# A small GpSimd fill behind every gather, and the gathers of a slot released by an older slot

## The edit

Behind each gather GpSimd fills 16 columns of a tile that nothing reads, each time other columns; the fill is neither waited for nor signalled. The gathers of slot s wait for the pair products of slot s-4 in place of slot s-3. Slot 2, which waited for the mix of slot 0, waits for nothing, and slot 3 waits for the mix of slot 0.

```diff
@@ tiles
         y_out = sb("y_out", [P, CHUNKS])
+        spacer = sb("spacer", [P, CHUNKS * TILES * 2, 16])
@@ GpSimd
             def after_round(i):
-                if i >= 1:
-                    pool.wait_ge(dotted, i)
-                elif i == 0:
+                if i >= 2:
+                    pool.wait_ge(dotted, i - 1)
+                elif i == 1:
                     pool.wait_ge(mixed, 1)

             for chunk in range(CHUNKS):
                 for q in range(QUARTERS):
                     after_round(chunk * QUARTERS + q - 2)
...
                             ).then_inc(gathered[chunk][q], 16)
+                            pool.memset(spacer[:, col, :], 0.0)
```

## The program it belongs to

```python
e = stack([tbl_f[ids[:, f]] for f in range(26)], axis=1)      # 512 x 26 x 64, the gathers
x = layer_norm(dense_t @ Wd.T)                                # 512 x 128
y = layer_norm(einsum('bnd,ed->bne', e, Ws))                  # 512 x 26 x 128
y = layer_norm(einsum('bne,pn->bep', y, Wsi))                 # mix 26 rows into 32
T = concatenate([x[:, None, :], swapaxes(y, 1, 2)], axis=1)   # 512 x 33 x 128
Z = einsum('bnd,bmd->bnm', T, T)                              # the pair products
z = layer_norm(Z[:, TRIL_I, TRIL_J] @ Wl.T) * mask
h = relu(concatenate([z, dense_t], axis=1) @ W_top1 + b_top1)
y = relu(h @ W_top2 + b_top2) @ W_top3
```

## The kernel as it stood

| | before |
|---|---|
| median of 3 executions | 214.14 us (213.33 to 214.27) |
| the profiled execution | 211.18 us, of which the span shown is 209.0 us |
| TensorE matmul busy | 152.6 us (73%) |
| GpSimd busy | 102.2 us (49%), 101.3 us of it in 104 gathers |
| VectorE busy | 99.0 us (47%) |
| ScalarE busy | 92.1 us (44%) |
| mean granted TensorE clock | 0.939 of full speed |
| chain of work that ended last | PE 44%, POOL 18%, DVE 14%, issue 11%, DMA 9%, ACT 3% |
| slot 0 turned at / slot 15 turned at | 16.27 us / 170.72 us |

### Profiler output for the unedited kernel

One profiled execution on the slowest core, in us unless ns is written; L12 is line 12 of the kernel. 1 busy time (PEld: TensorE's weight loads), 2 busy tenths in 40 slices (PEclk: granted clock), 3 DMA queues, 4 the chain that ended last, 5 costly groups with the idle time before them and its releaser, 6 DMA issues.

```text
span 209.0 us, 4046 instructions
## 1 busy us (share of the span) xinstructions
PE 152.6 (73%) x1586; PEld 93.9 (45%) x1586; DVE 99.0 (47%) x194; ACT 92.1 (44%) x227; POOL 102.2 (49%) x113
## 2 busy tenths in 40 slices
PE   0593869686769458965766668856857678999996
PEld 0332445443434434533344434433644435785385
DVE  2463955719286807270456282506364737441040
ACT  2613256454235764440364753413546543732252
POOL 3787661767764673377717565775274700000000
PEclk9999799999999757998799999988799999999998
DMA  5712223126113510011105410111054100034000
GB/s 116 269 25 75 78 67 109 25 61 247 26 29 110 93 27 19 9 25 25 25 9 148 68 29 16 29 26 25 4 147 69 25 6 3 0 106 66 0 0 0
DMA packets 19393, 11.70 MB, mean 56 GB/s; under 512 B 14256, under 2 KB 16816, under 8 KB 19376
## 3 DMA queue, kind: packets, MB, share of 16 engines
q1 hardware_dynamic: 14832, 7.90, 13.6%
q0 software_dynamic: 3328, 3.41, 8.1%
q10 hardware_dynamic: 1216, 0.15, 0.5%
HBM read 9.29 MB, written 2.16 MB: 55 GB/s over the span
## 4 chain that ended last, share of the span: by engine, by line
PE 44%; POOL 18%; DVE 14%; issue 11%; DMA 9%; ACT 3%; SPq 0%; DVEq 0%; ACTq 0%
POOL e_rows L364 18%; DMA e_rows<-table_dram,rows_sb 8%; PE proj_ps L464 7%; PE o_ps L479 6%; PE mix_ps L431 5%; PE quad_ps L442 5%; PE dots_ps L456 4%; DVE var_p L840 4%; PE turn_ps L423 3%; DVE e_prod L849 3%; DVE e_unit L877 3%; PE o_turn_ps L394 2%; DVE feats L864 2%; PE quad_ps L498 1%; PE mix_ps L498 1%
## 5 line engine op out<-in xcount | busy, mean ns | idle before, releaser
L364 POOL DMA_INDIRECT e_rows<-table_dram,rows_sb x104 | 101.3, 974 | 64.1 <-PE dots_ps L456 32.8
L431 PE MATMUL mix_ps<-mixw_sb,e_unit 128*128 128x192 f32 (+4 forms) x128 | 23.0, 325 | 27.1 <-DVE e_unit L877 27.1
L849 DVE TENSOR_TENSOR e_prod<-quad_ps,e_rows 128x384 f32<-128x384 f32 (+1 forms) x16 | 9.5, 591 | 62.8 <-PE quad_ps L442 62.8
L431 PEld LDWEIGHTS mix_ps<-mixw_sb,e_unit 128*128 128x128 f32 x128 | 20.0, 199 | 40.4 <-DVE e_unit L877 40.4
L464 PE MATMUL proj_ps<-f_sb,proj_w 128*128 128x512 f32 x64 | 36.1, 653 | 0.1
L840 DVE TENSOR_REDUCE var_p<-y_sq 128x16 f32<-128x512 f32 x32 | 21.7, 678 | 6.9 <-ACT y_sq L627 6.8
L627 ACT ACTIVATE y_sq<-proj_ps 128x512 f32<-128x512 f32 x32 | 18.9, 591 | 11.6 <-PE proj_ps L464 11.3
L642 ACT COPY f_sb<-mix_ps 64x512 f32<-64x512 f32 x32 | 18.6, 581 | 11.8 <-PE mix_ps L431 10.9
L442 PEld LDWEIGHTS quad_ps<-gram,e_cols 128*128 128x128 f32 x104 | 15.1, 214 | 13.9 <-ACT e_cols L635 12.3
L864 DVE TENSOR_TENSOR feats<-proj_ps,rstd_p 128x512 f32<-128x512 f32 x32 | 20.6, 685 | 0.6
L442 PE MATMUL quad_ps<-gram,e_cols 128*128 128x128 f32 x104 | 16.3, 300 | 3.7 <-ACT e_cols L635 3.7
(11 more groups left out here) (126 smaller groups left out, 168.4 us busy)
## 6 DMA issues: line engine op xcount, KB each, us to landing
z_dram<-z_mine SPq DMA_DIRECT2D x4, 512.0 KB, 3.2
e_rows<-table_dram,rows_sb POOLq DMA_INDIRECT x104, 2.4
w_sb<-w_dram SPq DMA_DIRECT2D x2, 512.0 KB, 5.6
wl_sb<-wl_dram SPq DMA_DIRECT2D x2, 512.0 KB
w_sb<-w_dram SPq DMA_DIRECT2D x1, 768.0 KB, 4.5
z_pairs<-z_dram SPq DMA_DIRECT2D x12, 64.0 KB
dense_sb<-dense_t_dram SPq DMA_DIRECT2D x1, 512.0 KB, 4.5
wl_sb<-wl_dram SPq DMA_DIRECT2D x1, 256.0 KB
```

The source lines that it names most:

```text
L364: pool.indirect_dma_start(out=e_rows[:, chunk, t, D * ab:D * (ab + 1)], out_offset=None, in_=table, in_offset=bass.IndirectOffsetOnAxis(ap ...
L431: mm = pe.matmul(mix_ps[:, PR * at:PR * (at + number)], e_unit[:, t, :], mixw_sb[:, t, lo:lo + number, :].rearrange("k b p -> k (b p)"), s ...
L849: dve.tensor_tensor(e_prod[:, 0:2 * nt, :].rearrange("p a d -> p (a d)"), quad_ps[:, 0:P * nt], e_rows[:, chunk, t0:t0 + nt, :].rearrange( ...
```

## Measured

The edit saved 4.5% of the run time.

| | before | after |
|---|---|---|
| median of 10 executions each | 213.33 us | 205.27 us |
| all executions | 211.25 to 215.17 us | 201.81 to 207.16 us |
| ratio, 95% interval | 1 | 0.9548 (0.9486 to 0.961) |
| the profiled execution | 211.18 us | 204.68 us |

The kernel became faster by about 4.5%. The ratio is taken from undisturbed executions alone, and so lies a little under the quotient of the two medians (0.962).

What follows compares the result with a forecast made beforehand. TensorE was taken as busiest in the slot loop but repeatedly held up by gathers. From 214.1 us: minus 10 waits, minus 3 slow stretches, plus 1.3 later first slot, plus 1 remaining waits, 203.4 us; predicted 203.5, range 198.5 to 213.5 us.

Steps and rivals of the forecast that it cites:

- Waits that go: TensorE's waits for gathered rows in the slot loop: of 10.8 us, about 10 us go and 0.8 us (slot 0) stay.
- The gate hardly binds any more: GpSimd's gate before each slot's gathers: opening a slot earlier leaves GpSimd about 18 us, so it should hardly bind.
- The price of the fill: Between GpSimd's gathers: the fill adds likely 0.18 us per interval, giving 1.43 us; seven intervals delay the first slot 1.3 us.
- The remaining 1 us of waits: TensorE in the slot loop: supply and demand nearly level, so short waits stay, costing some 1 us.
- The landing of a gather: After GpSimd's last gather: 2.1 us for landing, putting the last rows near 155 us.
- a way to a loss: GpSimd restarts after each fill: interval grows 0.4 us to 1.65 us, kernel about 220 us; slower by over 0.5%: 0.14.
- The clock: TensorE's slow stretches behind its longest waits: three cost about 1.5 to 1.9 us each; 3 us counted as saved.

## Review

### Why the prediction was right, and where it was off

**The main cause.** The gain comes from the gate alone. Before, the gathers of a slot were held until the pair products of three slots back, about one round before their rows were wanted. Most rounds took 8.4 to 9.5 us. The rows of a slot with six gathers, 1.25 us apart, were there 9.4 to 10.8 us after this gate opened, wherever TensorE waited for them, and those of a slot with eight after 11.5 to 11.9 us. So TensorE waited 10.8 us for rows. With the gate opened by the pair products of four slots back it waited 0.2 us. With this gate and no fill the kernel took 205.03 us, against 212.22 us for the kernel before on the same chip; the full change took 205.27 us, and the two needed the same from slot 1 to slot 15, 136.4 us. With the fill and the old gate it took 212.33 us.

**Waits that go: right.** The prediction took 10 of the 10.8 us of waits for rows off the time. The trace shows 10.0 us gone after slot 0, and with the waits the gathers and their landings left the chain.

**The gate hardly binds any more: right in effect.** GpSimd still waited 13.8 us at the new gate, but with no gate at all the kernel took 204.87 us and turned the last slot at the same time, so those waits cost nothing.

**The price of the fill: mis-sized.** The prediction added 0.18 us to each interval between gathers, and 1.3 us for a later first slot. The interval went from 1.25 to 1.26 us and the first slot was not later. The old trace had 0.30 us of idle between two gathers, and the fill of 0.12 us lies inside it. With the fill alone the ratio to the kernel before was 0.9985 (0.9941 to 1.0029). The Trainium skill, GPSIMD Engine Reference, section 2.1 Instruction dispatch, gives the dispatch of a GpSimd instruction as one indirect call of some tens of cycles. No run here shows that cost by itself, since the fill with all that belongs to it lengthened the interval by only 0.01 us.

**The remaining 1 us of waits: mis-sized.** It was counted because supply and demand were thought to run level at 1.43 us an interval. At 1.26 us they don't, and after slot 0 no wait for rows was left. The landing of a gather was put at 2.1 us; the trace before has 2.3 to 3.9 us, with a median of 2.4 us, which changes nothing here. The prediction also named a way to a loss, a GpSimd so slow that an interval takes 1.65 us. The small fill didn't cause that. With a fill of 512 columns and an interval of 1.66 us the kernel took 222.01 us, near the 220 us given for it.

**The clock: wrong in sign.** The prediction counted 3 us as saved, because TensorE ran slowly behind its longest waits, as if the waits were the reason. The rounds, without the waits for rows, did not get 3 us shorter but 2.9 us longer in sum. Two of the three slow stretches did go, and the rounds of slots 8 and 12 became 1.56 and 1.51 us shorter, though a slow stretch now lay at the head of round 13, which grew by 0.30 us. The third, at slot 6, had begun before the 2.42 us wait (the granted clock was 0.50 from 71 us on, the wait began near 72.9 us), and after the change it lasted to 84.6 us in place of 81 us. The rounds of slots 0 and 4 became slower (+1.33 and +1.64 us). With the fill alone the waits stood as before, and yet the round of slot 8 was fast: its slow stretch came and went without a change in the wait ahead of it. These are single profiled executions, but they agree. Without waits for rows the fifteen rounds took 144.5 us before and 144.8 us with the fill alone, and 147.4, 147.9 and 147.7 us in the change, with the gate alone and with no gate. Taking a wait away in front of a slow stretch is no proof that the stretch turns fast. What makes the clock fall in just these rounds is open: no run here changed it by itself.

**ScalarE behind the wait: left out.** The prediction took the whole wait of 2.42 us at slot 6 as gain. When it went, TensorE came to the turned rows while ScalarE was still scaling weights (3.63 us for five of them), and 0.8 us of the 2.9 us came from this. With no gate TensorE ran at full speed there and waited 2.17 us for the same copy of ScalarE.

The total of 203.4 us came out near the measured 205.27 us because the errors partly cancel, and that is luck. Charged and not spent were 1.3 us of fill and 1 us of waits; the rounds cost 5.9 us more than was thought. Net that is 3.6 us less gain than the 10.7 us of the sum, or 7.1 us. Slot 0 was turned 0.55 us earlier, which is no work of the gate or of the fill: GpSimd's first gather already started 0.37 us earlier, at 3.79 against 4.16 us, once VectorE had made the row numbers. This and 0.1 us more at the end make 7.5 us, the shortening of the profiled span (209.0 to 201.5 us). The medians, over all executions, differ by 8.1 us, and the median before came down from the 214.1 us of the sum to 213.3 us with more executions.

### What to carry to other kernels

A gate that only paces a producer costs time when its opening lies closer to the use of the data than issue and landing take. Compare that distance with the number of transfers times their interval plus one landing, slot by slot. A short instruction can be free where the trace shows idle between two of its neighbours, but only up to the width of that gap. Before a removed wait is counted in full, look at what the other engines do at that moment: here ScalarE took back 0.8 us of one wait of 2.42 us. Give the gain from a faster clock a chance of its own, since the clock may fall elsewhere, and look whether it fell before the wait or behind it.

### What was not expected of the hardware

Behind each gather GpSimd was idle for 0.30 us. A fill of 0.12 us left 0.18 us of it, so that the sum was still 0.30 us; a fill of 0.54 us left 0.16 to 0.17 us. Some 0.16 to 0.18 us thus lay ahead of each gather behind a short and behind a long fill, and the rest of the gap can take a fill.

TensorE's granted clock fell in the same rounds in three kernels without waits for rows. In the change the eight mixing matmuls at 21.18 us took 2.50 us; they took the same with the gate alone and with no gate, against 1.36 us in the kernel before. In each of the three the six linear matmuls of round 6 took 3.56 to 3.76 us, against 2.74 us elsewhere. The pair of projections took 1.91 us in the slow stretch and 1.02 us outside it, near a factor of two, and stretches inside the slow parts have a granted clock of 0.50, which is 1.2 of 2.4 GHz. The Trainium skill, TensorE: Matmul & The Clock Gate, section Part 1: The HAM clock gate, names these two levels, and the trace agrees.

The clock fell near 71 us while TensorE was idle for 1.33 us, waiting for VectorE's features, in the kernel before as in the kernel after. That wait alone doesn't bring the fall. With no gate TensorE waited as long for the same features, the pair products and projections behind were fast, and the clock fell only near 77 us:

```profile
72.02 0.77 PE L453 MATMUL dots_ps<-feats 128*32 128x33 f32 x64 [1.33 <-DVE feats L861]
...
73.10 1.02 PE L461 MATMUL proj_ps<-f_sb,proj_w 128*128 128x512 f32 x2
76.29 0.94 PE L439 MATMUL quad_ps<-gram,e_cols 128*128 128x128 f32 x6 [2.17 <-ACT e_cols L632]
77.06 1.70 PE L461 MATMUL proj_ps<-f_sb,proj_w 128*128 128x512 f32 x2
```

What does bring it was not tried.
